# Neighbour sums of a graph kernel: message rows sorted into 98 source buckets by plain scatters, summed on TensorE

**Profiler page.** One profiled execution on the slowest core, in us unless ns is written; L12 is line 12 of the kernel. 1 busy time (PEld: TensorE's weight loads), 2 busy tenths in 40 slices (PEclk: granted clock), 3 DMA queues, 4 the chain that ended last, 5 costly groups with the idle time before them and its releaser, 6 DMA issues. The chain is left out here.

```text
span 10952.7 us, 202800 instructions
## 1 busy us (share of the span) xinstructions
PE 6596.4 (60%) x45360; PEld 5428.3 (50%) x45360; DVE 5032.7 (46%) x19347; ACT 2781.7 (25%) x5002; POOL 8338.7 (76%) x6573
## 2 busy tenths in 40 slices
PE   1444444444444444444444468888888888888887
PEld 1443434343433433343433356666666666666665
DVE  2333333333333333333333376666666666666664
ACT  1111111111111111111111124434444444444443
POOL 1888888888888888888888647777777777777771
PEclk6666666666666666666666789999999999999996
DMA  9666666666666666666666677777777777777772
GB/s 223 111 111 110 110 111 110 111 110 110 110 111 110 111 111 111 111 110 110 111 111 109 137 224 213 207 205 209 208 209 207 208 208 207 207 207 208 206 208 72
DMA packets 2324608, 1668.37 MB, mean 152 GB/s; under 512 B 805096, under 2 KB 2108330, under 8 KB 2324042
## 3 DMA queue, kind: packets, MB, share of 16 engines
q0 software_dynamic: 642368, 671.51, 36.4%
q1 hardware_dynamic: 1250548, 857.23, 26.5%
q10 hardware_dynamic: 431639, 139.00, 5.2%
HBM read 1385.60 MB, written 315.22 MB: 155 GB/s over the span
## 5 line engine op out<-in xcount | busy, mean ns | idle before, releaser
L528 POOL DMA_INDIRECT rel_sum<-sums,row x3224 | 4996.7, 1550 | 1063.5 <-issue 737.8
L1129 POOL DMA_INDIRECT kv<-kv_rows,edge_words x3232 | 3256.5, 1008 | 991.8 <-issue 964.6
L476 PE MATMUL coef_ps<-same,spread 128*128 128x128 f32 x6448 | 1627.7, 436 | 3550.2 <-DVE spread L444 2883.4
L476 PEld LDWEIGHTS coef_ps<-same,spread 128*128 128x128 f32 x6448 | 1420.4, 325 | 3723.6 <-DVE spread L444 3050.6
L458 DVE TENSOR_TENSOR row<-moved,src_col 128x8 int32<-128x8 f32 x403 | 69.8, 173 | 3751.0 <-DMA rel_sum<-sums,row 3750.6
L440 DVE SCALAR_TENSOR_TENSOR same<-src_bc,src_col,later 128x128 f32<-128x128 f32 x3224 | 1120.4, 348 | 208.4 <-DVE row L458 161.1
L444 DVE TENSOR_SCALAR spread<-iota_n,rel_col,w_col 128x128 f32<-128x128 f32 x3224 | 1212.9, 381 | 0.0
L504 ACT ACTIVATE sums<-sum_ps 128x512 f32<-128x512 f32 x806 | 437.9, 594 | 2874.3 <-DMA rel_sum<-sums,row 2872.1
L1164 PE MATMUL ring_ps<-pick,q_win 128*128 128x128 f32 x6464 | 972.2, 296 | 220.8 <-DVE pick L1292 188.6
L1527 ACT ACTIVATE acc<-out_ps 128x1022 f32 x808 | 823.9, 1020 | 1084.5 <-DVE acc L1410 692.7
L498 ACT ACTIVATE coef<-coef_ps 128x512 f32<-128x512 f32 x806 | 481.8, 598 | 2306.8 <-PE coef_ps L476 2306.8
(11 more groups left out here) (172 smaller groups left out, 6241.4 us busy)
## 6 DMA issues: line engine op xcount, KB each, us to landing
q_win<-q_rows SPq DMA_DIRECT2D x3232, 64.0 KB
src_bc<-src_flat SPq DMA_DIRECT2D x403, 512.0 KB, 4.1
x_win<-in_x SPq DMA_DIRECT2D x3224, 64.0 KB
rel<-rel_flat SPq DMA_DIRECT2D x202, 512.0 KB
attr<-in_edge_attr ACTq DMA_DIRECT2D x804, 128.0 KB
kv<-kv_rows,edge_words POOLq DMA_INDIRECT x3232
rel_sum<-sums,row POOLq DMA_INDIRECT x3224, 3.6
head_marks<-mark_rows SPq DMA_DIRECT2D x208, 128.0 KB
```

Of the source, the lines that this page charges most:

```text
L476: last = nc.tensor.matmul(coef_ps[k][:, i, :], spread[:, b, j, :], same[:, b, j, :], start=True, stop=True)
L528: pool.indirect_dma_start(out=rel_sum[r], out_offset=bass.IndirectOffsetOnAxis(ap=row[:, b, j:j + 1], axis=0), in_=sums[:, b, j, :], in_of ...
L1129: pool.indirect_dma_start(out=kv[:, 2 * i + u, j, :], out_offset=None, in_=kv_rows, in_offset=bass.IndirectOffsetOnAxis(ap=edge_words[:, i ...
```

**Starting point.**

| | before |
|---|---|
| median time | 10946.35 us |
| profiled execution: its own time, span | 10954.41 us, 10952.7 us |
| PE, PEld busy | 6596.4 us (60%), 5428.3 us (50%) |
| DVE, ACT busy | 5032.7 us (46%), 2781.7 us (25%) |
| POOL busy | 8338.7 us (76%) |
| DMA packets, bytes | 2324608, 1668.37 MB |

**Task.**

```python
# layer 0: edge_row = src, edge_col = dst, edge_val = edge_weight
gathered = embeddings[edge_col] * edge_val[:, None]
relevant = jax.ops.segment_sum(gathered, edge_row, num_segments=N_NODES)
l0 = relevant @ W1 + relevant * embeddings @ W2
x = layernorm(x + l0)
# layer 1: attention over the same edges, 8 heads, softmax over the edges of a dst
logits = ((q[dst] * k[src]).sum(-1) + (q[dst] * e).sum(-1)) * SCALE
x = layernorm(x + segment_sum(softmax_by_dst(logits) * v[src], dst) @ Wo + bo)
```

**Modification.** Layer 0's messages are no longer added in HBM. Edges are taken in four portions of 101 groups (404 in all). In a portion, each message is a row of its own of 129 words: x row times weight, and the place of its `src` in its bucket of 128 nodes (98 buckets). VectorE makes a one-hot of every edge's bucket; a running count per bucket is kept in PSUM by TensorE, from which VectorE reads each edge's row number, so that GpSimd's scatter, without accumulation and without waits between scatters, puts the message into its bucket's stretch of the portion's table. Where the buckets begin comes from a count of the portion's edges (98 instructions on VectorE, ahead of portion 0, and for the others within the groups before); ends of the stretches are filled with zero rows. One portion later and one group behind, `back` reads the table in 101 steps of nine tiles; VectorE builds the 0/1 matrix of the rows' places, TensorE multiplies, and VectorE adds windows of three buckets to `rel_acc`, in SBUF, transposed. `nodes_one` reads `rel_acc` in place of the four tables.

The core of the diff (allocations, constants, the arithmetic of the bucket starts, and the removed body of `neighbours`, which stands above, are left out; `Turn` and `stretch` are a loop over pairs of groups like `Step` and `steps`):

```diff
--- before
+++ after
-REPLICAS = 4
+PORTIONS = 4
+PASS = 9
...
-    NG = -(-E // (G * P))
+    PG = -(-E // (G * P * PORTIONS))
+    NG = PG * PORTIONS
     T = NG * G
     NC = -(-T // P)
     TP = NC * P
+    BUCKETS = -(-N // P)
+    PT = PG * G
+    MW = D + 1
+    MSG_TILES = PT + BUCKETS + P
...
-    rel_sum = [nc.dram_tensor(f"rel_sum{r}", (N + P, D), F32).ap() for r in range(REPLICAS)]
+    msg_rows = [nc.dram_tensor(f"msg_rows{p}", (MSG_TILES * P, MW), F32).ap() for p in range(PORTIONS)]
...
+            rel_acc = sb("rel_acc", [P, (BUCKETS + 2) * P])
...
-                    table = rel_sum[r].rearrange("n d -> (n d)").rearrange("(z p k) -> z p k", z=ZC, p=P)
-                    for z in range(ZC):
-                        act.dma_start(table[z], zeros[:]).then_inc(prep_stored, 16)
...
+    LAG = PG + 1
...
+                def load_back(c, p):
+                    b = c.slot
+                    wait(sp, win_done, 3 * (c.g - 1))
+                    sp.dma_start(back[:, b], msg_rows[p][bass.ds((c.g - p * PG) * (PASS * P), PASS * P), :]
+                                 .rearrange("(t p) w -> p t w", p=P)).then_inc(back_in[b], 16)
...
+                def count(q, bucket, i, earlier):
+                    wait(dve, counted, earlier - 1)
+                    nc.vector.tensor_scalar(cnt_junk[:, i], hi_col[:, q * PT:(q + 1) * PT], bins[:, bucket], None,
+                                            ALU.is_equal, ALU.add, accum_out=cnt[:, bucket]).then_inc(counted, 1)
...
+                def hot_of(s):
+                    b = s.slot
+                    wait(dve, read_done, s.g * 4 - 3)
+                    nc.vector.tensor_tensor(
+                        onehot[:, b], hi_col[:, bass.ds(s.g * G, G)].rearrange("p (j a) -> p j a", a=1)
+                        .to_broadcast([P, G, BUCKETS]),
+                        bins_b[:].rearrange("p (a k) -> p a k", a=1).to_broadcast([P, G, BUCKETS]), ALU.is_equal
+                    ).then_inc(hot, 1)
+                def pick_of(s, h):
+                    b = s.slot
+                    if h == 0:
+                        dve.wait_ge(rel_in[b], s.uses * 16)
+                    wait(dve, exp_done, 2 * (s.g - 1))
+                    nc.vector.tensor_scalar(pick[:, b, h * 4 * P:(h + 1) * 4 * P], rel_bc[:, b, h * 4 * P:(h + 1) * 4 * P],
+                                            part[:, 0:1], None, ALU.is_equal).then_inc(picked, 1)
+                def position(s, a):
+                    b = s.slot
+                    dve.wait_ge(read_done, s.g * 4 + a + 1)
+                    wait(dve, pos_done, s.g * G + 2 * a)
+                    for i in range(2):
+                        j = 2 * a + i
+                        nc.vector.scalar_tensor_tensor(
+                            out=pos_junk[:, i], in0=rank_ps[:, i, :], scalar=1.0, in1=onehot[:, b, j, :],
+                            op0=ALU.mult, op1=ALU.mult, accum_out=pos[:, b, j:j + 1]).then_inc(pos_done, 1)
+                def rows_of(s, h):
+                    b = s.slot
+                    dve.wait_ge(pos_done, s.g * G + 4 * (h + 1))
+                    if h == 0:
+                        wait(dve, scattered[b], (s.uses - 1) * 16 * G)
+                    nc.vector.tensor_copy(row[:, b, 4 * h:4 * h + 4], pos[:, b, 4 * h:4 * h + 4]).then_inc(rows_ready, 1)
+                def place_of_rows(c):
+                    b = c.slot
+                    dve.wait_ge(back_in[b], c.uses * 16)
+                    wait(dve, win_done, 3 * (c.g - 1))
+                    nc.vector.tensor_tensor(
+                        place[:, b], iota_n[:].rearrange("p (a e) -> p a e", a=1).to_broadcast([P, PASS, P]),
+                        back[:, b, :, D:D + 1].to_broadcast([P, PASS, P]), ALU.is_equal).then_inc(placed, 1)
+                def keep_window(c, i, base):
+                    dve.wait_ge(win_done, c.g * 3 + i + 1)
+                    wait(dve, kept, c.g * 3 + i)
+                    here = rel_acc[:, bass.ds(base, BW)]
+                    nc.vector.tensor_tensor(here, here, win_ps[i], ALU.add).then_inc(kept, 1)
+                def body(s, lo):
+                    main, second = lo < NG, has_pass(lo)
+                    c, p = s.plus(-LAG), (lo - LAG) // PG
+                    counting = main_portion(lo) + 1 if lo < (PORTIONS - 1) * PG and 1 <= lo % PG <= COUNT_GROUPS else None
+                    ahead = s.plus(1)
+                    more = main and ahead_in(s)
+                    if second:
+                        place_of_rows(c)
+                        base = load_bases(c, p)
+                    if main:
+                        position(s, 0)
+                    if more:
+                        hot_of(ahead)
+                        pick_of(ahead, 0)
+                    if main:
+                        position(s, 1)
+                        rows_of(s, 0)
+                    if second:
+                        keep_window(c, 0, base[0])
+                    if main:
+                        position(s, 2)
+                    if more:
+                        pick_of(ahead, 1)
+                    if second:
+                        keep_window(c, 1, base[1])
+                    if counting is not None:
+                        for i in range(2):
+                            at = s.g * 2 + (i - 2 * ((counting - 1) * PG + 1))
+                            count(counting, bass.ds(at, 1), i, at + BUCKETS * counting)
+                    if main:
+                        position(s, 3)
+                        rows_of(s, 1)
+                    if second:
+                        keep_window(c, 2, base[2])
...
+                for k in range(BUCKETS):
+                    count(0, slice(k, k + 1), k % 2, k)
+                plan(0)
...
+                def rank(lhs, to, hot_cols, **kw):
+                    return nc.tensor.matmul(to, lhs, hot_cols, start=False, stop=True, skip_group_check=True)
+                def read(s, a):
+                    b = s.slot
+                    if a == 0:
+                        pe.wait_ge(hot, s.g + 1)
+                    pair = onehot[:, b, 2 * a:2 * a + 2, :]
+                    rank(ones_b[:], rank_ps[:, 1, :], pair[:, 0, :])
+                    rank(below_b[:], rank_ps, pair).then_inc(read_done, 1)
+                def settle(s, a):
+                    b = s.slot
+                    pair = onehot[:, b, 2 * a:2 * a + 2, :]
+                    pe.wait_ge(pos_done, s.g * G + 2 * (a + 1))
+                    rank(ones_b[:], rank_ps[:, 0, :], pair[:, 1, :])
+                    rank(from_b[:], rank_ps, pair)
+                def expand(s, k):
+                    b = s.slot
+                    if k == 0:
+                        pe.wait_ge(x_in[b], s.uses * 16 * G)
+                    pe.wait_ge(picked, s.g * 2 + k + 1)
+                    wait(pe, msg_ready, 2 * s.g + k - 1)
+                    for i in range(4):
+                        j = 4 * k + i
+                        mm = nc.tensor.matmul(exp_ps[k][:, i, :], pick[:, b, j * P:(j + 1) * P], x_win[:, b, j, :],
+                                              start=True, stop=True)
+                    mm.then_inc(exp_done, 1)
+                def window(c, i):
+                    b = c.slot
+                    at = [pe.snap(shifts[3 * i + t], min_val=0, max_val=t * P) for t in range(1, 3)]
+                    if i == 0:
+                        pe.wait_ge(placed, c.g + 1)
+                    wait(pe, kept, 3 * (c.g - 1) + i + 1)
+                    nc.tensor.matmul(win_ps[i].rearrange("p (s e) -> p s e", e=P), blank_b[:],
+                                     blank_b[:].rearrange("p (a e) -> p a e", a=1).to_broadcast([P, 3, P]),
+                                     start=True, stop=True)
+                    columns = [slice(0, P)] + [bass.ds(v, P) for v in at]
+                    for t in range(3):
+                        j = 3 * i + t
+                        mm = nc.tensor.matmul(win_ps[i][:, columns[t]], back[:, b, j, 0:D], place[:, b, j, :],
+                                              start=False, stop=True, skip_group_check=True)
+                    mm.then_inc(win_done, 1)
+                def body(s, lo):
+                    main, second = lo < NG, has_pass(lo)
+                    c, p = s.plus(-LAG), (lo - LAG) // PG
+                    if second:
+                        load_shifts(c, p)
+                    if main:
+                        read(s, 0)
+                    if second:
+                        window(c, 0)
+                    if main:
+                        settle(s, 0)
+                        read(s, 1)
+                        expand(s, 0)
+                        settle(s, 1)
+                        read(s, 2)
+                    if second:
+                        window(c, 1)
+                    if main:
+                        expand(s, 1)
+                        settle(s, 2)
+                        read(s, 3)
+                    if second:
```

(216 more changed lines are left out.)

335 lines of the change are left out of this document (195 added, 140 removed).

**Outcome.** The edit saved 6.1% of the run time.

The changed kernel takes 10276.56 us (median of 4 runs, 10266.18 to 10285.29) against 10943.2 us: a ratio of 0.9392, 95% interval 0.9374 to 0.9411. One of the four runs of before, at 11295.99 us, was in a slower state and is left out of the ratio. The profiled execution took 10279.39 us, with a span of 10277.8 us.

A forecast was written before the change was run, and what follows sets the result against it. The prediction took GpSimd to bound the changing stage, VectorE and DMA coming close. It summed 10946 - 5970 + 4525 + 460 + 130 - 70 - 40 to about 9980 us, put at 10100 us for gaps, range 9700 to 11000.

The forecast's parts named there:

- GpSimd bounds the stage: Neighbour-sum stage before the change: 1079 accumulating scatters fill 2000 us, 1.85 us each; 403 groups take about 5970 us.
- A plain scatter costs what attention's gather costs: Scatters after the change: 1.008 us and 0.31 us idle each, as attention's 128-row gather; 10.5 us a group on GpSimd.
- The strongest other side: Scatter's 1.55 us belongs to writing scattered rows to HBM: group stays 14.8 us, about 11450 us; slower by over 2%: 0.14.
- GpSimd, VectorE and the DMA engines are all near 10.5 us for a group: Scatter stage after the change, per eight-tile group: GpSimd 10.5 us, VectorE 8 to 10, DMA about 10.
- the 0.7 us that the forecast put on the group: Scatter stage: three resources near 10.5 us, coupled by two buffers, give an estimated 11.2 us for a group.
- 11.2 us for a group, 4525 us in all: Scatter stage of the changed kernel: 404 groups at an estimated 11.2 us each, 4525 us, in place of 5970 us.
- The tail of 102 steps at 4.5 us, 460 us: Behind the scatters: 102 groups of the second pass alone, about 4.5 us each, add 460 us.
- Counts, plans and pads less the dropped zero fill, 60 us net: First count, plans and pads cost some 130 us; dropping the zero fill of the tables returns about 70.
- nodes_one gives back 40 us: The nodes_one stage, with four reads fewer, becomes 40 us shorter.
- gaps that the sum left out: Gaps in the exchange between TensorE and VectorE, likelier than none: the sum of about 9980 us was put at 10100.

**Why the prediction was right, and which terms were mis-sized.**

The kernel became 6.1% faster because GpSimd, which bounds the neighbour sums, spends 1.03 us instead of 1.55 us in each indirect scatter once it no longer accumulates. The accumulation is the cause: with it taken out of the old kernel and nothing else changed (its sums are then incomplete), the scatter took 0.98 us and the kernel 9203 us; with only the bounds check taken out, the scatter stayed at 1.55 us and the kernel at 10957 us. What the change pays for being allowed to write plainly, which is the sorting, the reading back and the sums, costs 1073 us of the 1734 that plain writes give (10276.6 less 9203.5, and 10937.1 less 9203.5).

- *GpSimd bounds the stage, at 1.55 us and 0.30 us of issue for a scatter.* Right: in the old kernel with plain writes the shorter instruction explains 1735 us of gain (568 ns less in each of 3224 scatters, less 96 us of added idle time), and 1734 were measured. In the changed kernel the stretch of scatters went from 5992 to 4632 us.
- *A plain scatter costs what attention's gather costs, 1.008 us and about 0.3 us.* Right: 0.982 us in the old kernel with plain writes, 1.034 us in the changed one. Gather and scatter without accumulation have one price here, in either direction.
- *The strongest other side: the 1.55 us belongs to writing scattered rows, about 11450 us.* It does not; the run with plain writes to the same tables shows it.
- *GpSimd, VectorE and the DMA engines are all near 10.5 us for a group.* Too high for two of the three. The DMA engines were at 61% of 11.5 us, 7.0 us, where 10 were forecast: while the first portion is scattered, GpSimd's queue moves 24256 packets in 91 groups, 267 for a group, where additions took 1151, and holds the DMA engines for 15.6% of 11.0 us instead of 38.5% of 14.8, so that writing gave back 4 us of the 9.3. VectorE was busy for 58%, 6.6 us, where 8 to 10 were forecast, and waited 968 us for scatters to land. So the 0.7 us that the forecast put on the group for three nearly equal resources had a wrong reason, and that it came near the size needed is luck.
- *11.2 us for a group, 4525 us in all.* 11.5 us and 4632 us, 107 more. With the second pass left out it is 10.9 us, which is already 0.3 us above the 10.5 us that eight scatters at the gather's price come to: three stops of GpSimd just behind the starts of the zero fills of the tables, 101 us together, are a part of that. The second pass adds 244 us beneath the scatters: 133 by a longer scatter instruction and 109 by idle time, of which 43 are longer stops behind two of these fills. No run shows why the instruction is longer, and that the fills cause the stops is argued and not shown.
- *The tail of 102 steps at 4.5 us, 460 us.* This is the step that failed most: 6.0 us and 614 us. The forecast gave no working for its 4.5 us. In the tail VectorE and TensorE take turns: the matrix (1.36 us), TensorE's part (3.9 us) and the last window sum (0.55 us) in a row make 5.8 us. With TensorE's part at 2.7 us, as it was measured at a granted clock of 1.00, they would make an estimated 4.6 us, so the forecast left out either the turns or the lower clock. VectorE builds the matrix only after the last window sum of the step before, TensorE waits 2.1 us for it, and TensorE's granted clock stays at 0.77 of full speed. With the matrix built two sums earlier the step took 4.3 us and the kernel 10100 us; 0.5 us of that gain is a shorter wait, and 1.2 us is TensorE's own work at a granted clock of 1.00.
- *Counts, plans and pads less the dropped zero fill, 60 us net.* Too low by 42 us, and the forecast gave no source for it; 102 us came: the first scatter starts at 317 us, not 216.
- *nodes_one gives back 40 us.* About 20: from 265 us between the last scatter and the first gather to 244 behind the tail.

The sum was 9980 us and the forecast 10100, for gaps that the sum left out; 10277 came. The misses of the terms (107 + 154 + 42 + 20, less 22 since the old stretch was 5992 and not 5970 us, and less 10 from attention) make 291 us of the 297 between the sum and the result.

**What to carry to other kernels.**

Read the mean of an instruction that issues DMA beside a sister of it in the same trace that differs in one property: here one gather without accumulation gave the price of the changed scatter to 3%. An algorithm that only moves work off the bounding engine should be charged for its last lap, where it runs alone: what was overlapped for three portions stands bare for the fourth, and engines that alternate there can lose both the pauses and the clock. Before a large fill is issued, ask which queue's loads it may hold up, even where the DMA engines are not full.

**What the runs showed of the hardware that was not expected.**

- An indirect scatter of 128 rows of 512 bytes holds GpSimd for 1543 ns (median) with accumulation and 972 ns without; a bounds check adds nothing to the accumulating form (4996.7 us for 3224 with and without).
- The same rows left GpSimd's queue as 1151 packets of 456 bytes for a group with accumulation, and as 256 packets of 2050 bytes without.
- Rows of 516 bytes (129 words), most of them at offsets that are no multiple of 512, were scattered and read back, and did not make the DMA engines the bound: they were 61% busy at 169 GB/s.
- Eight loads on SyncE's queue that usually took 4 us to go out took 30 to 39 us soon after the start of a DMA of 6.6 MB from ScalarE's queue, at five of six such fills in two kernels, with the DMA engines 47 to 53% busy meanwhile. That the fill is the reason is not shown.
- In a loop in which TensorE waits 2.1 us of every 6.0 us its granted clock was 0.77 of full speed; with 1.6 us of every 4.3 us it was 1.00.
